# MLP weights: the order in which w2's and b2's loads are issued among w1's

### What is the reference?

```python
h = shift_token(x)
h = layernorm(h) * lg + lb
h = h @ w1 + b1                        # (n, 1024) @ (1024, 5460)
a, g = jnp.split(h, 2, axis=-1)        # 2730 each
h = a * jax.nn.gelu(g, approximate=False)
x = x + h @ w2 + b2                    # (n, 2730) @ (2730, 1024)
```

### Which lines change?

The two rows of b2 are issued ahead of the loop. In the loop over 22 w1 chunks, each odd step issues two w2 blocks and each even step one, until the 22 blocks are out, which is at the fifteenth step (n = 14). The waits, sizes and buffers are the same.

```diff
         for b in range(2):
             self.pool_nrm(e, cl, b)
-        for j in range(NH):
-            nw = self.pool_w1(e, cl, nw, W1B + j + 1)
-            wj = wj_of(j)
-            e.dma_start(out=self.w2b[0:wj, j, :], in_=self.fw2[l, 128 * j:128 * j + wj, :]).then_inc(s["w2"], 16)
+
         e.dma_start(out=self.w2b[42:44, NH - 1, :], in_=self.b2hl[l]).then_inc(s["w2"], 16)
+        for n in range(NH):
+            nw = self.pool_w1(e, cl, nw, W1B + n + 1)
+            for j in range(3 * n // 2, min(NH, 3 * (n + 1) // 2)):
+                wj = wj_of(j)
+                e.dma_start(out=self.w2b[0:wj, j, :], in_=self.fw2[l, 128 * j:128 * j + wj, :]).then_inc(s["w2"], 16)
         nw = self.pool_w1(e, cl, nw, NH + W1B)
```

### What did one profiled run look like?

How to read it: one execution, slowest core, us unless ns; L and a number is a source line. 1 busy time by engine, 2 the same in 40 slices (tenths; PEclk the granted TensorE clock), 3 DMA queues, 4 the chain that set the end, 5 groups by cost and what they waited for, 6 DMA issues and landing times.

```text
span 4052.3 us, 61585 instructions; the slowest of 8 cores (4043.1 to 4052.3 us)
## 1 busy us (share of the span) xinstructions
PE 3361.9 (83%) x19888; PEld 1646.6 (41%) x20256; DVE 1742.4 (43%) x3415; ACT 1275.5 (31%) x2474; POOL 1015.4 (25%) x1079
## 2 busy tenths in 40 slices
PE   3787699997884989987889788859899788678999
PEld 1444344443442434433444344424344344334444
DVE  2776422215775322233455567733221377632222
ACT  2665120104552211114343355512111255321110
POOL 3332331213333331201000133333221233333120
PEclk9998799998996999987888989969999899789999
DMA  5002490840002975823000300039366000269192
GB/s 93 27 22 22 47 114 7 79 64 1 1 2 22 100 68 63 91 50 47 17 22 22 90 1 2 2 34 121 34 59 85 1 2 2 22 69 99 33 152 73
DMA packets 413564, 188.18 MB, mean 46 GB/s; under 512 B 379414, under 2 KB 379670, under 8 KB 413260
## 3 DMA queue, kind: packets, MB, share of 16 engines
q0 software_dynamic: 394272, 137.63, 33.5%
q1 hardware_dynamic: 18988, 46.59, 3.5%
HBM read 304.77 MB, written 16.79 MB: 79 GB/s over the span
## 4 chain that ended last, share of the span: by engine, by line
PE 68%; DVE 12%; issue 9%; ACT 4%; POOL 3%; DMA 2%; DVEq 1%; SPq 0%; ACTq 0%; POOLq 0%
PE PS L839 29%; PE PS L828 15%; PE PS L714 4%; PE PS L781 3%; DVE a_c L1124 3%; PE PS L755 2%; DVE a_at L1149 2%; PE PS L982 2%; DVE a_rn L1132 2%; POOL m_nrm L584 2%; PE PS L1008 2%; PE PS L996 1%; PE PS L766 1%; PE PS L743 1%; PE PS L703 1%
## 5 line engine op out<-in xcount | busy, mean ns | idle before, releaser
L839 PE MATMUL PS<-m_ln,m_w1b 128*128 128x512 bf16 x5392 | 1204.0, 382 | 20.9 <-DVE m_ln L1268 7.8
L839 PEld LDWEIGHTS PS<-m_ln,m_w1b 128*128 128x128 bf16 x5504 | 539.9, 98 | 679.4 <-issue 40.0
L828 PE MATMUL PS<-m_w2b,m_h 128*128 128x512 bf16 (+1 forms) x2756 | 623.7, 383 | 51.9 <-DMA m_w2b<-b2hl 48.6
L1196 DVE SCALAR_TENSOR_TENSOR m_h<-PS,c_b1a,m_gbf 128x512 bf16<-128x512 f32 (+1 forms) x352 | 264.1, 750 | 866.5 <-ACT m_gbf L1551 866.5
L571 POOL DMA_DIRECT2D m_w1b<-fw x352 | 310.9, 892 | 963.4 <-PE PS L839 959.3
L1551 ACT ACTIVATE m_gbf<-PS,c_b1g 128x512 bf16<-128x512 f32 (+1 forms) x352 | 241.8, 687 | 967.3 <-PE PS L839 967.2
L1513 ACT ACTIVATE a_ex<-PS,a_mx 128x640 bf16<-128x640 f32 (+4 forms) x512 | 373.6, 731 | 445.0 <-DVE a_mx L1141 370.7
L828 PEld LDWEIGHTS PS<-m_w2b,m_h 128*128 128x128 bf16 (+1 forms) x2816 | 267.5, 98 | 402.7 <-issue 104.5
L714 PE MATMUL PS<-a_wqkv,a_xs 128*128 128x512 bf16 x1452 | 393.4, 397 | 32.3 <-issue 13.6
L1141 DVE TENSOR_REDUCE a_mx<-PS 128x1 f32<-128x640 f32 (+4 forms) x512 | 375.5, 734 | 40.0 <-PE PS L746 29.2
L1149 DVE TENSOR_TENSOR a_at<-PS,c_maskf 128x640 bf16<-128x640 bf16 (+4 forms) x512 | 229.1, 448 | 340.6 <-PE PS L755 333.1
(11 more groups left out here) (155 smaller groups left out, 3283.4 us busy)
## 6 DMA issues: line engine op xcount, KB each, us to landing
m_w1b<-fw POOLq DMA_DIRECT2D x336, 256.0 KB, 6.9
m_w2b<-fw POOLq DMA_DIRECT2D x84, 256.0 KB, 8.6
a_wqkv<-fw_qkv POOLq DMA_DIRECT2D x32, 384.0 KB, 16.0
n_xio<-x SPq DMA_DIRECT2D x16, 512.0 KB, 4.0
x_xr<-x SPq DMA_DIRECT2D x16, 512.0 KB, 6.0
x2spill<-c_X SPq DMA_DIRECT2D x16, 512.0 KB, 2.6
x_xr<-x2spill SPq DMA_DIRECT2D x16, 512.0 KB, 5.2
y<-c_X SPq DMA_DIRECT2D x16, 512.0 KB, 6.1
```

The lines of the kernel that those rows point to most:

```text
L828: i = e.matmul(reg, self.h2[0:kj, j, tt * 128:(tt + 1) * 128], self.w2b[0:kj, j, oh * 512:(oh + 1) * 512], start=(j == 0), stop=(j == NH - 1))
L839: i = e.matmul(reg, w[:, fc, :], self.ln2[:, fc, off:off + 512], start=(fc == 0), stop=(fc == NF - 1))
L1196: e.scalar_tensor_tensor(self.h2[0:wj, j, th * 512:(th + 1) * 512], self.pa[r % 3][0:wj, :], self.b1a_pp[0:wj, l * NH + j:l * NH + j + 1], ...
```

### How long did it take before?

| | |
|---|---|
| median of 3 timed runs | 4059.91 us (4053.32 to 4157.17) |
| profiled execution, its time | 4053.84 us |
| span of its slowest core | 4052.3 us (all cores 4043.1 to 4052.3) |
| PE busy | 3361.9 us (83%) |
| mean granted clock of that core | 0.916 |
| L839 matmuls (w1), busy | 1204.0 us, idle before 20.9 us |
| L828 matmuls (w2), busy | 623.7 us, idle before 51.9 us |
| m_w1b loads | 256.0 KB each, 6.9 us to landing |
| m_w2b loads | 256.0 KB each, 8.6 us to landing |

### What happened to the run time?

The kernel now needs 1.0% less time.

The kernel became about 1% faster: ratio 0.9898 to the kernel before, with a 95% interval from 0.9854 to 0.9943. The executions compared took 4012.72 and 4018.14 us, against 4053.32 and 4059.91 us before, so some 41 us went of the 58 that were forecast.

A forecast was written before the change was run, and what follows sets the result against it. The prediction took the issue order of loads, not TensorE, to set the pause before w2's matmuls: 48.6 us of pauses plus 9 of slow restart, 58 us off 4060, gives 4002 us, range 3985 to 4035.

The forecast's parts named there:

- The pause: Before the first w2 matmul of each of four MLP stages: 12.3 us waiting for the last-issued load, 48.6 us in all, vanishes.
- The slow restart: First 49 w2 matmuls after each pause: 13.09 us instead of 10.76 at a lower clock; 9 us over four stages vanishes.
- The queue of loads: First hidden-matmul pass: 130 GB/s needed against 126 moved; some 13 us of lag absorbable, so no or a few us of stall.
- The way to the other side: Strongest opposing case: queue keeps only 96 GB/s, w1 comes some 21 us late in each stage, giving about 4086 us.

### Why was the prediction right in its direction and too high in its gain?

The main cause of the 41 us gained is the end of the pause ahead of the first w2 matmul in the four MLP stages. TensorE waited there for a count that all 23 loads of w2 and b2 add to, and the last of them were issued behind w1's loads, when the w1 pass had already ended. With all 23 out by the fifteenth of 22 chunks the pauses fell from 50.2 us to 1.7 in sum on the slowest core, and the w2 passes behind them from 640.8 to 632.9 us. The forecast of 4002 us, 58 below the 4060 before, named the same cause. Between the two slowest cores 48.5 us came from the pauses and 7.9 from the w2 passes behind them; the w1 passes took back 12.8, and all other code 2.3. Point by point:

- The pause, forecast at 48.6 us: 48.5 measured between the slowest cores. The forecast had read it on core 4, where the four pauses were longest (50.2 us in sum, against 43.6 to 47.7 on the seven other cores), so the others had less to gain. It needs both parts of the change. With b2's rows moved alone the ratio was 0.9998 (0.9986 to 1.0011) and the gaps stayed at 40.7 to 47.1 us; with the faster pace and b2's rows last, 35.0 to 36.9 us of gaps remained.
- The slow restart, forecast at 9 us: 7.9 measured. Before, 49 w2 matmuls after 12.3 us of rest took 13.09 us, where 49 ahead of it took 10.76; after, without the rest, 88 took 19.31, or 10.75 for 49. The first seven of the 49, from 613.40 to 616.00 us, ran at a granted clock of 0.50, the lower of its two levels (1.2 GHz), where ahead of the rest it had been 1.00 (2.4 GHz). The Trainium skill, "TensorE: Matmul & The Clock Gate", section "Part 1: The HAM clock gate (the "warmup" mystery)", says that TensorE runs at 1.2 GHz after it has been idle and at 2.4 GHz once it has been busy again for a while. By that rule, closing a pause gives back more than the pause, and the trace agrees, with 7.9 us over the four stages.
- The queue of loads, forecast to cost "no or a few us of stall", since 13 us of lag could be absorbed. This step failed. In the profiled execution the w1 passes of the slowest core became 12.8 us longer (1277.5 to 1290.3), of which 6.8 us are waits for w1 by the trace; the rest is not split up here. The forecast had set 130 GB/s asked for against 126 given and found 2 us of lag, with room for 13 by the median landing of 7.3 us. It left out that a lag already stands when the stage begins: on core 4 of the kernel before, w1 loads issued at 475 us, near the start of the pass, took up to 16 us to land, which leaves room for 5. With one w2 block for each w1 chunk 0.78 MB are asked for in 7.0 us, or 112 GB/s; the queue moved up to 132 until the lag was gone, and then 115. With three for two, 130 are asked for and 127 to 131 were moved, so the lag stays until w2 is out. The landing of w1 rose from 7.3 to 15.1 us in the median and to 22.0 at most on core 4, over the 21 us at most between a slot's refill and its use. The pace shows that it is this: with six w2 blocks for five w1 chunks the passes were 1276.9 to 1280.0 us, with two for one 1286.2 to 1310.0. It does not happen in every execution: in a repeat of the whole change all cores had 1275.5 to 1280.6.
- What was not thought of: the time is that of the slowest of eight cores, and a loss of clock in the linear attention now chooses it. In that repeat the w1 passes cost nothing and the kernel still took 4018.29 to 4022.38 us, since on three cores the stretch between the second and third MLP stage took 909.5 to 911.9 us instead of 892.2 to 894.0. The mean granted clock of that stretch was 0.837 to 0.840 on the three and 0.857 to 0.866 on the others. Where neither loss struck, cores ended at 3990.8 to 4001.9 us. That this is the forecast 4002 or below it is partly luck, as without such a loss cores before ended at 4043.1 to 4052.3: some 50 us gained, not 58.
- The way to the other side, w1 late by 21 us in each stage and 4086 us in all, did not come: even with two w2 blocks for each w1 chunk the worst core's w1 passes were 1310.0 us, 31 us over those of before in all four stages together, and that kernel took 4036.84 us, which is still faster than before.

What stays open is whether closing the pauses makes that loss of clock more frequent. Stretches of 907 us or more from the second to the third MLP stage were on 0 of 8 cores before and 0 of 8 after in the first profiles, on 2 of 8 with b2's rows moved alone, where the pauses are still there, on none of the 4 cores read with b2's rows last, on 3 of 8 with six for five, 2 of 8 with two for one, 3 of 8 in the repeat of the change and 7 of 8 with half of w2's bytes. Its size, some 14 to 22 us, is much the same with and without the pauses. The core spans of all the executions compared point to more: with the pauses (the kernel before, and b2's rows moved alone) 25 of the 144 core spans on record reach 4056 us, some 10 us above the middle of the others; without pauses and without waits for w1 (six for five, and half of w2's bytes) 15 of 24 reach 4008, which lies as far above the middle of their others. These 24 are of three executions only, and a span doesn't tell which stretch was long, so this is a hint and not shown. No run here shows what sets the loss off.

### What carries over to other kernels?

When a wait for one count of many loads ends on the last one issued, look for its place in the queue and not at its name: moving only the named load puts the next one in its stead, and all must be out early. Before loads are moved forward on a shared queue, compare the rate asked for in the new stretch with the highest rate the trace shows, and start from the lag that stands at the stretch's beginning; what is left over must work that lag off, or the refills of the buffers come late on some cores. A pace that just fits (six for five here, with three chunks to spare before the end) closed the pause as fully as a faster one, though here the kernel was not clearly faster by it than with three for two (ratio 0.9889 against 0.9898 and 0.9904).

### What did the runs show of the hardware that was not expected?

- What stayed the same at the queue's ceiling was the engines' busy share and not the bytes: with one w2 block for each w1 chunk, three for two and two for one the share stopped at 1.25 to 1.32, while the highest rates read were 132, 135 and 141 GB/s as more of the bytes were w2's, whose rows have 1024 values in a run where w1's have 128. The Trainium skill, "DMA: Bandwidth & Descriptors", section "Specifications", gives 512 bytes as the least transfer for full rate. The trace agrees in direction: 379414 of the 413564 packets of the kernel before are under 512 bytes, and the stream moved more at the same share when more of it was w2's longer rows. No run here changes the packet size alone.
- A wait of 3 us can cost clock as well: 3.1 us for w1 on core 4 after stood in a window of 20 us with a granted clock of 0.91, between windows of 1.00. The 12.3 us pause had brought its window of 14 us down to 0.65. On the other cores of the same execution no wait for w1 was longer than 1.7 us, and none of them shows such a fall.
- In the linear attention the same program, on cores of one execution, got 0.84 or 0.97 of the clock over 150 us, and took 909.5 or 894.0 us for the stretch. It came in the kernel with the pauses too (907.6 and 913.3 us on two cores with b2's rows moved alone), and for a metric of the slowest core its some 17 us weigh much beside the 41 that the change gained.
